# A graph layer with experts: mixing and routing in one stage, with an idle product on TensorE for each tile

## The edit

`combine` and `route` become one stage, `combine_and_route`, whose loop over the tiles is written out. The addition of the bias moves to the first stage, on GpSimd, and its sum is stored in `x_with_bias`. The normalisation moves from VectorE to ScalarE, which writes it twice, into the two rows that are sent, with its shift worked out on VectorE. Routing is done for four batches of 16, 14, 12 and 8 tiles as the loop passes them, with one scan for the running counts; each batch's rows are scattered after it. The block table and the fillers move from `experts` into this stage. On TensorE one product whose result nobody reads (a 128x128 identity with a 128x256 tile) stands in front of each tile's transposes.

The diff's core:

```diff
 # project_and_mix, GpSimd; called one turn ahead of the stores of xT and proj
+            def add_bias(i, b):
+                pool.wait_ge(x_in[b], 16 * i + 16)
+                pool.wait_ge(xb_stored[b], 16 * i)
+                pool.tensor_tensor(xb[:, b, :], xt[:, b, :], bias[:, :], ALU.add).then_inc(biased[b], 1)
+                pool.wait_ge(biased[b], i + 1)
+                hold(pool)
+                pool.dma_start(xb_d[ds((2 * i + b) * P, P), :], xb[:, b, :]).then_inc(xb_stored[b], 16)
 # its loads also wait for it
+                sp.wait_ge(biased[b], i)
...
-            combine(nc, x, xnT_d, agg_d, mix, b_out, router, ident, eps_col, x2, xn, logits)
-            route(nc, xn, x2, logits, sent_d, counts, out)
-        experts(nc, sent_d, counts, w1T, w3T, w2T, ident, zeros, out)
+        combine_and_route(nc, xb_d, xnT_d, agg_d, mix, router, ident, eps_col, sent_d, tab, turns_i, out)
+        experts(nc, sent_d, tab, turns_i, w1T, w3T, w2T, ident, zeros, out)
...
+    E, B = EXPERTS, 3
+    BATCHES = ((0, 16), (16, 30), (30, 42), (42, NT))
...
+        def batch_due(t):
+            for k, (t0, t1) in enumerate(BATCHES):
+                if min(t1 + 1, NT - 1) == t:
+                    return k
 # SyncE
+            for t in range(NT):
+                load(t)
+                for t0, t1 in BATCHES:
+                    if t == t1 + B:
+                        begin_output(t0, t1)
+            begin_output(*BATCHES[-1])
+            sp.wait_ge(table_ok, 1)
...
+            sp.wait_ge(fillers_in, 16 * (E + 1))
+            sp.wait_ge(out_begun, 16 * begun)
 # GpSimd
+            for k, (t0, t1) in enumerate(BATCHES):
+                pool.wait_ge(slots_ok, 3 * k + 3)
+                for c in range(2):
+                    pool.wait_ge(copied[c], t1)
+                hold(pool)
+                for t in range(t0, t1):
+                    for c in range(2):
+                        pool.indirect_dma_start(sent_d, bass.IndirectOffsetOnAxis(slot_i[:, t, c:c + 1], 0), rows[:, t, c, :], None,
+                                                bounds_check=E * CAP - 1, oob_is_err=False).then_inc(sent, 16)
+            pool.wait_ge(sent, 32 * NT)
 # VectorE: route(k) is the routing of before on w = t1 - t0 tiles; in place of the doubling sums
+                dve.tensor_tensor_scan(so_far[k][:, :, :].rearrange("p e t -> p (e t)"), resets[k][:, :, :].rearrange("p e t -> p (e t)"),
+                                       taken[k][:, :, :].rearrange("p e t -> p (e t)"), 0.0, ALU.mult, ALU.add).then_inc(chosen_ok, 1)
...
 # VectorE, end of a tile
+                dve.reciprocal(rs[:, b:b + 1], sd[:, b:b + 1]).then_inc(rs_ok, 1)
+                if more:
+                    add_graph_part(t + 1)
+                dve.wait_ge(rs_ok, t + 1)
+                dve.scalar_tensor_tensor(shift[:, b:b + 1], mv[:, b, 0:1], -1.0, rs[:, b:b + 1], ALU.mult, ALU.mult).then_inc(shift_ok, 1)
+                k = batch_due(t)
+                if k is not None:
+                    route(k)
 # ScalarE
+            def normalise(t, c):
+                b = t % 2
+                return act.activation(rows[:, t, c, 0:DIM], x2[:, t, :], ACT.Identity, bias=shift[:, b:b + 1], scale=rs[:, b:b + 1]).then_inc(copied[c], 1)
...
+            for t in range(NT):
+                deviation(t)
+                if t >= 1:
+                    normalise(t - 1, 1)
+                    keep_turned(t - 1)
+                if t >= 2:
+                    keep_logits(t - 2)
+                act.wait_ge(shift_ok, t + 1)
+                normalise(t, 0)
...
+                k = batch_due(t)
+                if k is not None:
+                    act.wait_ge(exponents_in, k + 1)
+                    w = BATCHES[k][1] - BATCHES[k][0]
+                    act.activation(equal[:, 0:w, :], work[:, 0:w, :], ACT.Exp).then_inc(exponents, 1)
 # TensorE
+            for t in range(NT):
+                if t + 1 < NT:
+                    attention_part(t + 1)
+                if t:
+                    expert_logits(t - 1)
+                pe.matmul(p_total[:, 0:DIM], ident[:, :], mix[:, 0, :], start=True, stop=True)
+                turn_nodes(t)
+                if t == NT - 1:
+                    expert_logits(t)
+                k = batch_due(t)
+                if k is not None:
+                    w = BATCHES[k][1] - BATCHES[k][0]
+                    pe.wait_ge(chosen_ok, k + 1)
+                    pe.matmul(p_rank[:, 0:w * E], ones[:, :], so_far[k][:, :, 0:w], start=True, stop=False)
+                    pe.matmul(p_rank[:, 0:w * E], upper[:, :], taken[k][:, :, 1:w + 1], start=False, stop=True).then_inc(ranked, 1)
```

More of the change, by code:

```diff
@@ L219, in _ @@
         def _(pool):
-            @turns(pool, TURNS)
+            def add_bias(i, b):
[5 more added lines that the diff above has]
+                pool.dma_start(xb_d[ds((2 * i + b) * P, P), :], xb[:, b, :]).then_inc(xb_stored[b], 16)
+            pool.wait_ge(bias_in, 16)
+            add_bias(0, 0)
+            add_bias(0, 1)
+            @turns(pool, TURNS, last=True)
             def _(i):
@@ L1184, in combine, with combine_and_route @@
+def combine_and_route(nc, xb_d, xnT_d, agg_d, mix, router, ident, eps_col, sent_d, tab, turns_i, out):
+    E, B = EXPERTS, 3
+    BATCHES = ((0, 16), (16, 30), (30, 42), (42, NT))
+    MOST = max(t1 - t0 for t0, t1 in BATCHES)
     with ExitStack() as ctx:
         sb, ps, sem, sems, hold = tools(nc, ctx, "comb")
-        xt, ag, xT = sb("x", [P, 2, DIM]), sb("agg", [P, 2, AGG]), sb("xT", [P, 2, KC * P])
-        bias, rw, xb = sb("bias", [P, DIM]), sb("rw", [P, KC, E]), sb("xb", [P, 2, DIM])
@@ L1188, in combine @@
[L1188 to L1204, removed]
-        block = ctx.enter_context(nc.Block())
-        @block.sync
[L1209 to L1283, removed]
-                    dve.wait_ge(sd_ok[b], i + 1)
-                    dve.reciprocal(rs[:, b:b + 1], sd[:, b:b + 1]).then_inc(rs_ok[b], 1)
-                    if more:
-                        add_graph_part(*following)
-                    dve.wait_ge(rs_ok[b], i + 1)
-                    dve.wait_ge(turned[b], i)
-                    dve.wait_ge(kept[b], i)
-                    dve.tensor_scalar(xn[:, b, :], x2_t, mv[:, b, 0:1], rs[:, b:b + 1], ALU.subtract, ALU.mult).then_inc(xn_ok[b], 1)
@@ L1349, in route @@
-def route(nc, xn, x2, logits, sent_d, counts, out):
-    E, RB, W = EXPERTS, 5, 8
-    whole = NODES // (W * P)
-    pieces = [(W * j, W, P) for j in range(whole)]
-    pieces += [(r // P, 1, min(P, NODES - r)) for r in range(whole * W * P, NODES, P)]
-    with ExitStack() as ctx:
-        sb, ps, sem, sems, hold = tools(nc, ctx, "route")
-        out_begun = sem("out_begun")
+        xb, ag, xT = sb("xb", [P, B, DIM]), sb("agg", [P, B, AGG]), sb("xT", [P, B, KC * P])
+        rw = sb("rw", [P, KC, E])
@@ L1360, in route @@
+        den, rden, gr, xa = sb("den", [P, B, GHEADS]), sb("rden", [P, B, GHEADS]), sb("gr", [P, B, DIM]), sb("xa", [P, B, DIM])
+        stats, mv, sd, rs, shift = sb("stats", [P, 2, 6]), sb("mv", [P, 2, 2]), sb("sd", [P, 2]), sb("rs", [P, 2]), sb("shift", [P, 2])
+        xT2 = sb("xT2", [P, 2, KC * P])
+        x2 = sb("x2", [P, NT, DIM])
+        rows = sb("rows", [P, NT, 2, SENT])
+        logits = sb("logits", [P, NT, E])
         iota_i, node_i, code = sb("iota_i", [P, E], I32), sb("node_i", [P, NT], I32), sb("code", [P, NT, 2], I32)
@@ L1379, in over_nodes @@
-        def over_nodes(a):
-            return a.rearrange("p (o e) -> p o e", o=1).to_broadcast([P, NT, E])
+        prob, work, equal, index = (sb(n, [P, MOST, E]) for n in ("prob", "work", "equal", "index"))
+        chosen = sb("chosen", [P, 2, MOST, E])
+        most, total, first = sb("most", [P, MOST]), sb("total", [P, MOST]), sb("first", [P, MOST])
+        top, slot, slot_i = sb("top", [P, 2, MOST]), sb("slot", [P, MOST, 2]), sb("slot_i", [P, NT, 2], I32)
+        taken = [sb(f"taken{k}", [P, E, t1 - t0 + 1]) for k, (t0, t1) in enumerate(BATCHES)]
@@ new lines, in combine_and_route @@
+        so_far = [sb(f"so_far{k}", [P, E, t1 - t0 + 1]) for k, (t0, t1) in enumerate(BATCHES)]
+        resets = [sb(f"resets{k}", [P, E, t1 - t0 + 1]) for k, (t0, t1) in enumerate(BATCHES)]
+        TB, J, ENTRIES = BLK // P, NP // BLK, NBLK + 2
+        counts = sb("counts", [P, E])
+        filler = sb("filler", [P, TB, SENT])
+        cap_i, cap_f, cnt, step_i, step_f = sb("cap_i", [1, E], I32), sb("cap_f", [1, E]), sb("cnt", [1, E]), sb("step_i", [1, J], I32), sb("step_f", [1, J])
+        filled, nblk, ends = sb("filled", [1, E, J]), sb("nblk", [1, E]), sb("ends", [1, E])
@@ new lines, in combine_and_route @@
+        blk_i, blk_f = sb("blk_i", [1, ENTRIES], I32), sb("blk_f", [1, ENTRIES])
+        past, which, took, begins = sb("past", [1, ENTRIES, E]), sb("which", [1, ENTRIES]), sb("took", [1, ENTRIES, E]), sb("begins", [1, ENTRIES])
+        row_f, row0 = sb("row_f", [1, ENTRIES]), sb("row0", [1, ENTRIES])
```

(166 more changed lines are left out.)

266 lines of the change are left out of this document (98 added, 168 removed).

## The computation

```python
xn = layernorm(x)
x = x + graph_attention(xn, edges) + linear_attention(xn) + b_out
f = layernorm(x)
probs = softmax(f @ router_w.T)            # 8 experts
top, idx = top_k(probs, 2); gates = top / (sum(top) + 1e-9)
out = x + sum_k gates_k * w2[idx_k] @ (silu(w1[idx_k] @ f) * (w3[idx_k] @ f))
```

## Baseline

| what | value |
|---|---|
| time, median of 3 runs | 2450.7 us (2448.05 to 2452.53) |
| the profiled execution | 2451.82 us |
| its span | 2449.9 us |
| PE, DVE busy | 82%, 69% |
| ACT, POOL busy | 44%, 48% |
| 1440 to 1460 us (`combine`): PE, DVE busy | 17.87, 18.35 us of 20 |
| the same stretch: granted clock of PE, DMA rate | 0.70, 145 GB/s |
| 1540 to 1560 us (`route`, scatter): PE, DVE, POOL busy | 0, 3.06, 15.26 us of 20 |
| the same stretch: granted clock of PE, DMA rate | 0.50, 102 GB/s |

### One profiled run, no edit

One profiled execution on the slowest core, in us unless ns is written; L12 is line 12 of the kernel. 1 busy time (PEld: TensorE's weight loads), 2 busy tenths in 40 slices (PEclk: granted clock), 3 DMA queues, 4 the chain that ended last, 5 costly groups with the idle time before them and its releaser, 6 DMA issues. The chain is left out here.

```text
span 2449.9 us, 46999 instructions
## 1 busy us (share of the span) xinstructions
PE 1999.6 (82%) x12040; PEld 1683.3 (69%) x12040; DVE 1694.9 (69%) x4295; ACT 1069.0 (44%) x2272; POOL 1183.2 (48%) x1240
## 2 busy tenths in 40 slices
PE   5999669888988989889887781004999999999997
PEld 4888546666666666666665671004999999999997
DVE  4888577777777777777775995113676666667675
ACT  2555333333333333333332442213666666666664
POOL 1333277777777777777773223750222222222222
PEclk8999878888888888888887875556999999999998
DMA  6222366666666666666664444216777767777775
GB/s 193 90 89 87 103 179 192 187 194 194 193 192 193 190 190 193 193 193 193 193 192 118 145 143 152 101 68 193 187 191 184 196 181 198 183 190 192 184 193 141
DMA packets 249311, 414.21 MB, mean 169 GB/s; under 512 B 48166, under 2 KB 171116, under 8 KB 249156
## 3 DMA queue, kind: packets, MB, share of 16 engines
q1 hardware_dynamic: 184900, 257.78, 33.1%
q0 software_dynamic: 64384, 156.14, 27.2%
HBM read 342.42 MB, written 73.02 MB: 170 GB/s over the span
## 5 line engine op out<-in xcount | busy, mean ns | idle before, releaser
L612 POOL DMA_INDIRECT edge_G<-node_table,edge_idx x784 | 760.5, 970 | 241.4 <-issue 235.6
L1594 POOL DMA_INDIRECT out_x<-ffn_y,ffn_tags x108 | 197.1, 1825 | 598.6 <-ACT ffn_y L1755 325.4
L887 PE MATMUL edge_O<-edge_G,edge_oh 128*128 128x264 f32 x1568 | 473.3, 465 | 0.0
L887 PEld LDWEIGHTS edge_O<-edge_G,edge_oh 128*128 128x128 f32 x1568 | 354.2, 233 | 75.5 <-issue 0.5
L851 PE MATMUL edge_R<-edge_erw,edge_oht 128*128 128x32 f32 x1582 | 219.3, 295 | 102.0 <-ACT edge_oht L785 101.8
L812 ACT ACTIVATE edge_W<-edge_q 128x56 f32<-128x56 f32 x112 | 24.8, 221 | 627.9 <-DVE edge_q L717 627.9
L851 PEld LDWEIGHTS edge_R<-edge_erw,edge_oht 128*128 128x128 f32 x1582 | 211.0, 214 | 125.8 <-issue 88.8
L1650 DVE TENSOR_TENSOR ffn_w_low<-ffn_w_whole,ffn_w_high 128x1368 fp32r<-128x1368 f32 x165 | 265.7, 1637 | 26.4 <-ACT ffn_w_high L1741 25.5
L1741 ACT ACTIVATE ffn_w_high<-ffn_w_whole 128x1368 fp32r<-128x1368 f32 x165 | 228.4, 1384 | 8.8 <-DMA ffn_w_whole<-in_w2T 6.8
L732 DVE TENSOR_TENSOR edge_G<-edge_G,edge_W 128x1792 f32<-128x1792 f32 x112 | 225.6, 2014 | 0.2 <-ACT edge_W L812 0.2
L1682 DVE TENSOR_TENSOR ffn_h_low<-ffn_h,ffn_h_high 114x512 fp32r<-114x512 f32 x162 | 112.2, 693 | 113.2 <-ACT ffn_h_high L1773 113.2
(11 more groups left out here) (296 smaller groups left out, 5756.6 us busy)
## 6 DMA issues: line engine op xcount, KB each, us to landing
edge_dstb<-in_dst_cols SPq DMA_DIRECT2D x114, 448.0 KB
ffn_w_whole<-in_w1T SPq DMA_DIRECT2D x56, 684.0 KB, 4.8
ffn_w_whole<-in_w3T SPq DMA_DIRECT2D x56, 684.0 KB, 6.3
ffn_w_whole<-in_w2T SPq DMA_DIRECT2D x56, 684.0 KB
aggregate<-edge_osum SPq DMA_DIRECT2D x112, 132.0 KB, 2.4
ffn_xr<-rows_by_expert SPq DMA_DIRECT2D x56, 258.0 KB, 2.7
edge_G<-node_table,edge_idx POOLq DMA_INDIRECT x784
node_table<-proj_proj POOLq DMA_DIRECT2D x50, 144.0 KB, 2.1
```

Of the source, the lines that this page charges most:

```text
L612: pool.indirect_dma_start(G[:, b, t, :], None, table, bass.IndirectOffsetOnAxis(idx[:, half, b, t:t + 1], 0)).then_inc(gathered[b], 16)
L887: pe.matmul(pO[c][:, 0:AGG], oh[:, c, t, :], G[:, b, t, 0:AGG], start=(t == 0), stop=False)
L1594: pool.indirect_dma_start(out, bass.IndirectOffsetOnAxis(tags[:, b, tt, 0:1].bitcast(I32), 0), y[:, b, tt, :], None, bounds_check=NODES - ...
```

## Measured

New time over old: 0.951, so faster.

The changed kernel takes 2328.4 us (median of 4 runs, 2328.34 to 2332.05) against 2449.5 us before (4 runs): a ratio of 0.951, 95% interval 0.949 to 0.952, or 121 us less.

What follows compares the result with a forecast made beforehand. It took mixing, ranking, sending, table and fillers, one after another, as the bound: 330 us. Tiles 145, routing 44, sends 21 plus 2.5, start and barrier 7 made 220, 110 less; first stage 1 more: 2342 us, 2312 to 2373.

Steps and rivals of the forecast that it cites:

- 110 us less in the new stage: Between the edge stage and the experts: 220 us instead of 330, as sends run beside later tiles.
- Only the last 16 sends stick out, 21 us and a landing: Scatter to the experts' rows: sends run beside later tiles; the last 16, at 1.29 us each, add 21 us, landing 2.5.
- The block table and the fillers: Between sending and the experts' first loads: both were to vanish under the sends instead of standing after them.
- Routing in four pieces of 11 us, estimated from one piece of about 29 us: Ranking inside the tile loop: both engines stop for each piece of 64 to 128 columns; 44 us in all.
- 2.9 us a tile, 145 us: Mixing loop: about 2.6 us on VectorE without its normalisation, raised to 2.9 for TensorE close behind and the idle product.
- The idle product costs up to 1.0 us a tile, half if it lifts the clock: TensorE in mixing: two more products of the first kind, up to 1.0 us if the clock stays, half if lifted.
- The addition on GpSimd in the first stage is off its path, 1 us: First stage: an addition on GpSimd and a store per tile lie off its path; 1 us allowed.
- The strongest way to the other side: New stage: unpipelined tiles at about 4.3 us, routing pieces near 25 us each; kernel about 2466 us; slower by over 0.2% 0.03.

## Review

### Why the prediction held, and which of its terms were off

The main cause, shown: the scatter to the experts' rows, 100 sends on GpSimd of 1.29 us each, runs beside the mixing of later tiles instead of after it. With everything else of the change kept and the sends held until the last routing, the kernel took 2430.0 us, 101.6 more than the 2328.4 us of the changed kernel; the whole change brought 121.

The prediction was 2342 us (2312 to 2373) by 110 us less in the new stage and 1 us more in the first. The stage gave 129 (330.3 to 201.2 us), the first stage took 14.7, and the stretch of the edges, which no line of the change touches, gave 8.8. Term by term:

- *Only the last 16 sends stick out, 21 us and a landing.* Right, and a little short: from the last routing's end (1509.1 us) to the last send's end it is 25.0 us, since 19 sends were left, the last three of the third of four batches among them. From there to the experts' first step it is 10.4 us more, landing and the stage's end. The block table and the fillers, 23 us on the path before (1645 to 1668 us), vanished under the sends as forecast.
- *Routing in four pieces of 11 us, estimated from one piece of about 29 us.* Right: the pieces took 10.9, 10.6, 10.2 and 12.1 us, the last with 3.1 us of waiting for logits in front. Small operations shrank less than their columns did (574 ns at 400 columns, 291 at 128), and ScalarE's table change, 1.28 us, is there each time.
- *2.9 us a tile, 145 us.* This is the mis-sized step. A tile took 2.28 us before the first routing and 2.41 on the mean of the loop (149.6 us less 31.6 for three routings, over 49); with the first tile's 4 us that is 122 us, 23 fewer than forecast. The forecast took the old tile's 2.76 us, less the normalisation of 0.41, as about 2.6 us of VectorE, and added 0.3 for TensorE. The second part was near: VectorE waits 0.26 us a tile for TensorE's mixing product before the first routing. The first part was not: VectorE's own work is 1.98 us a tile (31.2 us busy of 36 before the first routing). Three things were wrong there.
  - The difference was rounded up: 2.76 less 0.41 and 0.15 more for the shift is 2.50.
  - The old tile's 2.76 us held waits as idle time, about 0.27 us (VectorE was busy for 121.9 us of the 135.3), and TensorE's 0.3 came on top of them.
  - It held another wait that the rows show only as duration. The clamp of the weight sums, an operation of 8 columns on VectorE, took 165 ns at best and 372 on the mean while GpSimd added the bias, up to 728, which is GpSimd's 727 ns addition. With that addition left out of the old kernel the clamp took 170 ns. There this gave a tile only 0.09 us, because more than half of it came back as other waits.
- *The third load buffer* has no term in the forecast, which took the loads for no limit. With two buffers the changed kernel took 2345.6 us and its tile 2.70 us before the first routing, so it is the third that keeps the loads from setting the tile's time.
- *The idle product costs up to 1.0 us a tile, half if it lifts the clock.* Too high: it did lift the granted clock (over the loop 0.87 with it and 0.79 without), and its net cost was 0.09 us a tile before the first routing and none that shows between the first two. Without it the kernel took 2325.6 us, with it 2328.4, ranges overlapping; the loop took 147.8 and 149.6 us. Its two instructions a tile take 36.1 us of TensorE and the faster clock takes 16.3 us off the others; VectorE's wait for the mixing product is 18.3 us with it and 13.0 without. So TensorE does end waits here, and the product made them no shorter.
- *The addition on GpSimd in the first stage is off its path, 1 us.* Wrong: the first gather came 14.7 us later (9.6 to 14.7 in four kernels with this stage). VectorE's two-input subtraction there took 415 ns before and 604 on the mean beside the addition (60 to 260 us), with cases up to 1056. With the addition left out and the store kept, it took 416 ns and the first gather came 13.9 us earlier, while the kernel took 2322.6 us. I looked at GpSimd's free time and not at whom it holds up. The Trainium skill, page "SBUF — State Buffer", section "Who interferes with whom", says that a VectorE instruction with two inputs in SBUF contends with a GpSimd instruction that reads SBUF, and that the loser waits for the whole of the other. The durations here agree: 1056 ns is 415 and most of the addition's 748.
- *The strongest way to the other side*, tiles in an unpipelined chain at 4.3 us and routings at 25 us each, did not come near.

So the path of the forecast was right, and that its middle lay within 14 us was partly luck: 23 us too much for the tiles and 9 us that the edges gave unasked stood against 14 us too little for the first stage and 5 for the time from the last routing to the experts.

What stays open: why the edges take 8 to 9 us less. Their gathers took 970 ns on the mean before and 956 after, 14 ns for each of 784, or 11 us; in the two kernels with an addition on GpSimd left out it was 963. The code of the stage is the same in all. Nor is it shown why the 13.9 us that the first stage gave back without the addition became only 6 us at the end: the untouched edges and tiles took 4.8 and 2.7 us more there. Nor is it shown what set the old tile once the clamp was short, or why the 5.3 us less of waiting for TensorE without the idle product brought the loop only 1.8 us; 2.5 us more of waiting for the loads are part of it.

### What to carry to other kernels

When one engine's serial work (here a scatter of 130 us) waits for a decision over all tiles, make the decision in batches that shrink towards the end: what sticks out is the last batch, and four routings of 11 us were a small price for 100 us. Before moving work to an idle engine, ask whose operations it will lengthen: a mean far above the minimum in an operation's durations is a wait that no idle column shows. And a higher granted clock is not yet a gain: work that is added to raise it takes the engine's time as well, here more than it gave back; count the time of a tile, not the clock. Where a wait is compared between two kernels, see that both sums hold the same tiles: the stage's first load alone is 13.5 us.

### What the runs showed of the hardware that was not expected

- An operation of 8 columns on VectorE took up to 728 ns beside an addition on GpSimd, and 163 to 173 ns in all 50 tiles with that addition left out. Beside GpSimd's sends it took up to 454 ns in four of 50 tiles, and 163 to 173 ns with the sends held back.
- 72 indirect sends beside the tile loop, with the DMA engines' share at 0.90 in the stretch measured, left it at 149.6 us against 149.7 with no sends beside it.
- One more product of two instructions per tile lifted TensorE's granted clock over the tile loop from 0.79 to 0.87 and changed the kernel's time by nothing that these runs can tell (2328.4 and 2325.6 us).
- The same gather in a stage of the same code took 970 ns on the mean in one kernel, 963 in two and 956 in four others, which differed in other stages only.
